# An entry of the first group moved into the attention stage before it, and gate work re-ordered in the last group

## The edit

A new class `Lead` holds the entry of group 0: `y` (8 matmuls with Wo for one tile) and `turned` (8 transposes) on PE, `sums` (+ x), `enter` (+ bo, statistics) and `entered` (h) on DVE, `deviation` (square root) and `copied` (hT) on ACT, `load` on SP. Its tiles lie in two buffers that now live through the whole kernel: `wide`, which is `Qblk[0]` in the attention stage and then cT, x, x1 and h, and `even`, which is `cw[0]` and then `hT`. In group 7 of the attention stage each engine runs its part of the entry between its own steps, in the two banks of `ps_kv`. SP loads `cT` and `x` of group 0 when the scores of group 6 are done, and those of group 1 when `x1` is. The fast stage passes over y0, y1, t0, t1. In the fallback branch a small stage does the same.

The setup of the initial states goes from DVE to POOL; ACT no longer waits for it, but for the last DVE instruction (`weighed`). In the last group, steps of the gate change places on DVE, ACT, PE and SP. Core of the diff:

```diff
+class Lead:
...
+    def load(self, sp):
+        sp.dma_start(self.cT, self.a["c_scr"][0]).then_inc(self.c_in.sem, 16)
+        sp.dma_start(self.xs, self.a["x_lb"][0].rearrange("p t d -> p t d")).then_inc(self.x_in.sem, 16)
+        sp.wait_ge(self.x1_done.sem, self.x1_done.at(0, 1))
+        sp.dma_start(self.cT, self.a["c_scr"][1]).then_inc(self.c_in.sem, 16)
...
+    def turned(self, pe):
+        pe.wait_ge(self.h_done.sem, self.h_done.at(0, 1))
+        for j in range(TT):
+            pe.wait_ge(*self.ring.free(0, f"t{j}"))
...
+    def sums(self, dve):
+        ring = self.ring
+        dve.wait_ge(self.x_in.sem, self.x_in.at(0, 16))
+        for j in range(TT):
+            dve.wait_ge(*ring.full(0, f"y{j}"))
...

 attend_window_phase
@@ sync
             rounds(sp, NG, load, 1)
+            sp.wait_ge(s_ps.sem, s_ps.at(NG - 2, PAIRS))
+            lead.load(sp)
@@ gpsimd
             m.start(pool)
+            lead.start(pool)
@@ vector, group
                 softmax(t, 3)
+                if last:
+                    lead.sums(dve)
                 weights(t, 3)
+                if last:
+                    lead.enter(dve)
+                    lead.entered(dve)
@@ tensor, group
                 scores(t, 3)
+                if last:
+                    lead.y(pe, 0)
                 turn(t, 1)
                 context(t, 0)
+                if last:
+                    lead.y(pe, 1)
                 turn(t, 2)
...
                 turn(t, 3)
+                if last:
+                    lead.turned(pe)
                 context(t, 3)
@@ scalar, group
                 context(t, 2)
+                if last:
+                    lead.deviation(act)
                 turned(t, 3)
+                if last:
+                    lead.copied(act)
                 context(t, 3)

 fast_phase
@@ sync
-            load(FIRST)
-            load(FIRST.next())
...
-            for g in range(4):
+            for g in range(NG - 1):
                 gate_store(g)
             store(LAST)
@@ gpsimd: the memsets and copies of win0, wout0, wrow0, own0, which were DVE's
@@ vector
-            enter(FIRST)
-            entered(FIRST)
+            front.skip_reads(dve, "dve", 0, "y0", "y1")
@@ vector, last group (- where it was, + where it is)
                 maxima(i, ch, 0)
-                    gate_stats(0)
                 leave(t.prev(), i)
                 causal_products(i, 0)
+                    gate_stats(0)
                 normalise(t, ch, 0)
+                    gate_rows(0)
+                    gate_stats(1)
                 step_weights(i, ch, 0)
-                    gate_rows(0)
...
                 maxima(i, ch, 1)
-                    gate_stats(1)
+                    gate_rows(1)
                 normalise(t, ch, 1)
+                    gate_stats(2)
                 step_weights(i, ch, 1)
-                    gate_rows(1)
                 exponents(i, ch, 1)
                 weights(t, ch, 1)
+                    gate_rows(2)
@@ vector, after it
-            gate_stats(2)
             causal_products(NG, 1)
-            gate_rows(2)
@@ tensor, last group
                 blocks(i, back, "go0", KC, [(kt[:, g, :], atT[:, 1, g, :]) for g in by_g])
+                    gate_turn(0)
                 blocks(i, back, "so1", KC, [(wout[:, g, :], v[:, g, halves[0]]) for g in by_g])
-                    gate_turn(0)
                     gate_score(0)
@@ tensor, tail
-            for g in range(5, NG):
-                gate_turn(g)
-                gate_score(g)
+            gate_turn(5)
+            gate_turn(6)
+            gate_score(5)
+            gate_turn(7)
+            gate_score(6)
+            gate_score(7)
@@ scalar, last group
                 row_exponentials(i, 0)
+                    gate_deviation(0)
                 take(i, "to0", atT[:, 1])
-                    gate_deviation(0)
+                    gate_deviation(1)
+                    gate_copy(0)
-                    gate_copy(0)
                 row_exponentials(i, 1)
                 take(i, "to1", atT[:, 1])
-                    gate_deviation(1)
                 take(i, "vt1", vt[1][:])
+                    gate_deviation(2)
                 take(i, "wo", wrow[:])
+                    gate_copy(2)
                 exponentials(i, 1)
-                    gate_copy(2)
@@ scalar, tail
-            gate_deviation(2)
             take(NG, "o1", oT[:, :, P:2 * P])
-            for g in range(4, NG - 1):
-                gate_copy(g)
+            gate_copy(4)
+            gate_copy(5)
             gate_deviation(3)
+            gate_copy(6)
             gate_copy(NG - 1)
```

## The computation

```
x1 = x + xattn(layernorm(x), ctx)      # sampled cross attention: 16 heads, 5 samples a head
     K, V = ctx Wk, ctx Wv;  Q = h Wq;  offsets = Q Woff
     sk, sv = linear interpolation of K, V at position (token + offset)
     xattn = softmax(Q . sk) sv, then Wo, + bo
x2 = x1 + attn(layernorm(x1))          # recurrent: chunks of 16 tokens, states W_in, W_out
     q, k, v = short_conv(h Wq), ...; lr = softplus(h Wlr)
     for each chunk: read the states, write them, two softmax steps on them
out = x2 + expert[argmax(layernorm(x2) gate)] (layernorm(x2))
```

## Baseline

| | us |
|---|---|
| median of three runs | 1219.58 |
| the runs | 1213.76, 1219.58, 1223.68 |
| the profiled execution | 1217.85 |
| its span, first to last instruction | 1216.1 |
| span of stage 2 (attention), about | 115.5 to 483 |
| span of stage 3 (fast), about | 483.5 to 1087 |
| busy PE, DVE, ACT, POOL | 1061.4, 813.3, 494.7, 320.2 |

### Its profile

The page is one execution under the profiler, slowest core; times in us unless marked ns, Lnnn a source line. Parts: engine busy times, 40 slices in busy tenths (PEclk is TensorE's granted clock), DMA queues, the critical chain, the costliest instruction groups (busy, mean ns, idle before and its releaser), DMA issues. The chain is left out here.

```text
span 1216.1 us, 18598 instructions
## 1 busy us (share of the span) xinstructions
PE 1061.4 (87%) x6220; PEld 787.6 (65%) x6220; DVE 813.3 (67%) x1592; ACT 494.7 (41%) x954; POOL 320.2 (26%) x265
## 2 busy tenths in 40 slices
PE   5993999999999963698999999999999987875997
PEld 4883566666666652477878776968696876763443
DVE  4565286778778883357888787979688876633332
ACT  1220255776676774134444443434252534310110
POOL 0344376677577662000000000000000000011553
PEclk9997898989889975788999999999899987765999
DMA  4281410222021000100010101010010031046541
GB/s 153 87 333 59 82 42 1 59 58 57 2 58 35 18 18 32 56 1 35 1 53 1 53 2 54 1 53 2 2 53 1 18 105 70 36 159 261 158 144 58
DMA packets 59924, 75.12 MB, mean 62 GB/s; under 512 B 37758, under 2 KB 42302, under 8 KB 57792
## 3 DMA queue, kind: packets, MB, share of 16 engines
q1 hardware_dynamic: 52384, 53.05, 13.7%
q0 software_dynamic: 5152, 12.59, 3.2%
q10 hardware_dynamic: 2304, 8.39, 1.7%
HBM read 56.71 MB, written 22.81 MB: 65 GB/s over the span
## 5 line engine op out<-in xcount | busy, mean ns | idle before, releaser
L1196 POOL COPY fw_x<-fw_x 128x1024 f32<-128x1024 f32 x8 | 8.3, 1040 | 536.0 <-DMA xh_scr<-fw_x 502.4
L556 POOL TENSOR_TENSOR aw_wtent<-aw_tent,aw_e 128x1760 f32<-128x1760 f32 x32 | 100.7, 3145 | 114.1 <-DVE aw_e L552 114.1
L745 PE MATMUL aw_psum_kv<-all_xWv,aw_c 128*128 128x512 f32 x256 | 124.6, 633 | 0.0
L528 POOL TENSOR_TENSOR aw_tent<-all_const,all_ix 128x1760 f32<-128x1760 f32 x32 | 100.6, 3145 | 5.1 <-POOL aw_wtent L556 4.6
L851 ACT ACTIVATE aw_cT<-aw_psum_av 32x256 f32<-32x256 f32 x128 | 80.5, 629 | 38.7 <-PE aw_psum_av L774 37.6
L733 PE MATMUL aw_psum_kv<-aw_c,all_xWk 128*128 128x352 f32 x256 | 81.6, 474 | 9.5 <-POOL aw_A L632 9.5
L2020 PE MATMUL ex_psum_y<-ex_We,ex_gT 128*128 x184 | 85.0, 607 | 0.0
L745 PEld LDWEIGHTS aw_psum_kv<-all_xWv,aw_c 128*128 128x128 f32 x256 | 49.4, 203 | 52.9 <-issue 51.1
L539 DVE TENSOR_TENSOR aw_prod<-aw_tent,aw_psum_s 128x1760 f32<-128x1760 f32 x32 | 63.5, 1984 | 23.8 <-ACT aw_tent L534 17.3
L1510 PE MATMUL fw_psum_front<-all_xWo,fw_cT 128*128 128x512 f32 x128 | 66.0, 666 | 11.7 <-DMA fw_cT<-c_scr 11.4
L733 PEld LDWEIGHTS aw_psum_kv<-aw_c,all_xWk 128*128 128x128 f32 x256 | 49.0, 196 | 35.2 <-POOL aw_A L632 9.6
(11 more groups left out here) (265 smaller groups left out, 2256.7 us busy)
## 6 DMA issues: line engine op xcount, KB each, us to landing
ex_We<-expert SPq DMA_DIRECT2D x1, 8192.0 KB, 22.4
aw_craw<-ctx SPq DMA_DIRECT2D x8, 704.0 KB, 4.8
xh_scr<-fw_x SPq DMA_DIRECT2D x10, 512.0 KB, 3.6
pj_x<-x_tok SPq DMA_DIRECT2D x8, 512.0 KB, 3.6
q_scr<-pj_QT ACTq DMA_DIRECT2D x8, 512.0 KB, 2.9
aw_Qb<-q_scr SPq DMA_DIRECT2D x32, 128.0 KB, 3.4
c_scr<-aw_cT ACTq DMA_DIRECT2D x8, 512.0 KB, 2.7
fw_cT<-c_scr SPq DMA_DIRECT2D x8, 512.0 KB, 4.8
```

Of the source, the lines that this page charges most:

```text
L528: return nc.gpsimd.tensor_tensor(self.tent[r][:], bc(rows, 1, self.nu * NK), bc(ix, 2, self.wr), ALU.subtract)
L556: return eng.tensor_tensor(self.wtent[:], self.tent[r][:], bc(self.e[:].rearrange("p u k -> p (u k)"), 2, self.wr), ALU.mult)
L745: mm = nc.tensor.matmul(ps_kv[:, j % 2, :], rows, Wv[:, c, :], start=(c == 0), stop=(c == KC - 1))
```

## Timing with the edit

New time over old: 0.9895, so faster.

| | before | changed |
|---|---|---|
| median, us | 1219.3 (8 runs) | 1205.4 (8 runs) |
| all runs, us | 1213.8 to 1223.7 | 1196.7 to 1211.2 |
| the profiled execution, its span | 1217.85, 1216.1 | 1205.31, 1203.1 |
| mean clock of TensorE | 0.904 | 0.913 |

The changed kernel takes 0.9895 of the time of before, 95% interval 0.9872 to 0.9918: 12.8 us less (13.9 by the medians). The forecast was 1202, with a range of 1195 to 1211. The value lies in the range, 3.4 us above the forecast.

What follows compares the result with a forecast made beforehand. Stages stand in a row with barriers between, so each stage's length counts in full. The terms -23.8 + 4.1 + 1.1 + 0.5 + 0 + 2.8 - 2.0 gave -17.3 us, so 1202 us from the 1219.58 median; range 1195 to 1211.

Steps and rivals of the forecast that it cites:

- (a): Head of the fast stage: group 0's entry taken out, q2 starting about 0.6 us in; -23.8 us (-24.3 to -21.1).
- (b): Attention group 7: y0, y1 fit holes, but transposes ahead of context(3) delay it, the store and the barrier; +4.1 us.
- (c): Head of the fast stage: the first two projections now fall in TensorE's half-clock cold start; +1.1 us (0.5 to 2).
- (d): Head of the attention stage: GpSimd raises 11 more counters before memsets that TensorE awaits; +0.5 us (0 to 0.7).
- (e): Head of the fast stage: GpSimd's four memsets and 16 copies, at most 23.4 us, ready for group 0; 0 us.
- (f): Last group: moved gate statistics delay normalise(0), while an earlier gate copy helps the turned softmax; +2.8 us (0 to 4.8).
- (g): Tail: turns ahead of scores cover waits for ScalarE's copies, one more turn at full clock; -2.0 us (-6.8 to -0.5).
- signs that would have shown the forecast wrong: The stretch from 463 us to q2 shrinking by less than 15 us, or the last group giving up over 5 us.
- The queues pay more: Group 7 and gate: low clock, y0 and y1 overrun holes, +8 for +4.1, +4.8 for +2.8; 1208 us, chance 0.17.
- Fewer holes, higher clock: Group 7 and tail: filled holes keep TensorE's clock high, +2 for +4.1, -5 for -2.0; 1197 us, chance 0.13.
- The change does not do what it says: Group 0: waits for GpSimd's setup or counters take back some 8 us of the gain; 1210 us, chance 0.08.
- Other side: Group 0's projections and first steps: TensorE's clock stays low for about 45 us, costing 22; 1224 us, chance 0.02.

Runs made afterwards that it cites:

- e9_context_first: Changed kernel with both loops written out, group 7's lead transposes moved behind context(3), root and copies later too; 1176.2 us, 0.9687 of the kernel before.
- e12_turn0_late: Changed kernel with both loops written out, gate_turn(0) put back behind si1 and so1 in TensorE's list; 1185.8 us, 0.9757 of the kernel before.
- e4_gate_only: Kernel before with only the moves of the gate's work (last group, tail), without the moved entry; 1212.2 us, 0.9961 of the kernel before.
- e3_setup_on_vector: Changed kernel with the setup of initial states (four memsets, 16 copies) back on VectorE; 1209.9 us, 0.9948 of the kernel before.
- e8_before_pad42: Kernel before with 42 never-run instructions added to TensorE's list in the fallback branch; 1222.3 us, 1.0055 of the kernel before.

## Afterwards

### Why the forecast was nearly right, step by step

(a) **Entry out, -23.8.** Right: from VectorE's first operation to q2 24.43 us before, 0.66 after, so -23.8. The path through ScalarE's counters cost nothing that can be seen.

(b) **Entry in group 7, +4.1.** Right in size and mechanism: `context(3)` is 4.95 us later than in the earlier trace rows, 0.92 of it inherited, so +4.0; e9_context_first takes this off by order alone. The root follows the load of its table at once, 475.22 + 1.28 and 476.52. The Trainium skill, "ScalarE: Activation LUTs", section "What ACT_TABLE_LOAD costs", has a drain beside the load; no run here shows it.

(c) **Cold start, +1.1.** Right: from q2 to the last projection 26.94 us before (507.94 to 534.88), 28.03 after (488.99 to 517.02): +1.1.

(d) **Head of the attention stage, +0.5.** Too small: GpSimd's first memset is 1.05 us later (118.25 and 117.20), 0.19 of it from the stage before. +0.9. It is the term of the counters, 0.05 us each, which measured more like 0.08.

(e) **Setup on GpSimd, 0.** Right, and not near the edge: 491.21 to 496.6 us, 5.4 us. The bound of 23.4 us came from rows of larger forms; the small copies took 0.19 to 0.29 us, and a memset of 512 columns 0.52 us, where the same form took 1.68 in the earlier trace rows (why was not looked into). Left on VectorE it would have cost 4.25 us ahead of q2.

(f) **Gate in the last group, +2.8.** (Its parts as listed add up to 2.9.) It was +0.2 at the projection of group 7. By the table: `gate_stats(0)` +2.7 (forecast 2.9), `stats(2)` +1.4 (from `ti1`, +1.17, to the product 1029.49, +2.58; forecast 1.5), the copy ahead of the exponentials -1.9 (2.58 to 0.66; forecast 1.9). The step that failed is the middle one, a net +0.4 for the overflow of `rows(0)` and `stats(1)` and the table load; measured -1.5. The products si1 and so1 took 1.16 and 1.06 us where the kernel before had 1.88 and 1.92 at the low clock. That is 1.6 us of the 1.9. The transposes that now stand ahead of them go together with this in nine traces of nine (see e12_turn0_late), which the forecast had not reckoned with; by what mechanism is open.

(g) **Tail, -2.0.** It was -3.2 (from the projection to the next stage 28.50 us before, 25.28 after; e4_gate_only has 23.05, so the size is good to some 2 us). The waits are as forecast, 1.18 us before score(7) for 1.4, plus one of 0.80 before turn(7) that I had not seen. More work stood at full clock: score(5) took 1.95 us, 3.58 in the earlier trace rows.
```profile
1061.58 1.95 PE L1739 MATMUL fw_psum_front<-fw_Wg,all_even 128*128 128x8 f32 x16
1064.33 1.79 PE L1728 MATMUL fw_psum_front<-all_const,fw_e 128*128 128x128 f32 x8 [0.80 <-DVE fw_e L1539]
1065.91 3.42 PE L1739 MATMUL fw_psum_front<-fw_Wg,all_even 128*128 128x8 f32 x16
1070.51 3.58 PE L1739 MATMUL fw_psum_front<-fw_Wg,all_even 128*128 128x8 f32 x16 [1.18 <-ACT all_even L1904]
```

The terms measured: -23.8 + 4.0 + 1.1 + 0.9 + 0 + 0.2 - 3.2 = **-20.8 us**, where the forecast had -17.3. To this come **+7.5 us** at the two jumps back, for which the forecast had no term, and the 0.5 us of scatter from group 0 to 1. The sum, -12.8, agrees with the spans (-13.0). So the forecast is as close as it is because two errors of opposite sign stand against each other: 3.5 us too little gain in the terms, mostly in (f) and (g), and the 7.5 us of the jumps, which it left out. Of the signs that would have shown the forecast wrong, none came: the stretch from `turn(2)` to q2 shrank from 44.7 to 24.8 us, and the last group gave up 0.2 us.

**The rivals.** "The queues pay more" (1208): no, both holes held. "Fewer holes, higher clock" (1197): partly, in the tail and at si1, about 3 us (1.2 and 1.9). "The change does not do what it says" (1210) foresaw a loss of 8 us and named group 0's waits; a loss of about that size came, with another cause, in groups 3 and 5. "Other side": the clock was low for some 6 us from q2 on, as forecast. The rule of the Trainium skill, "TensorE: Matmul & The Clock Gate", Part 1, that activity lifts the clock from a low resting state fits q2 (clock 0.54 from 489 to 495 us) and doesn't explain the low stretches of the attention stage, which begin while TensorE is busy for 3.69 of 4 us.

### What to carry to other kernels

When code is added or removed on an engine, compare the periods of the loops behind it, also of those that the change doesn't touch: a second idle time, marked "issue", among the first instructions after a jump is the sign, and moving the code by some instructions or writing the loop out is the test (here 6 us for moving, 8 to 18 us for writing out). A step laid into an engine's queue costs what stands behind it: lay it behind the last instruction that the barrier waits for, even where the hole ahead of it looks free. A median over runs that scatter by 12 us can't show a term of 3 us; the distance between two events of one trace can, if it is short. Over the last group the same code differed by 1.6 us from trace to trace (turned softmax at 49.01 and 47.41), so compare several traces before giving a term of that size a cause.

### What the runs showed of the hardware that I had not expected

- A jump back of the fast stage's loop costs TensorE 1.5 to 2.1 us of idle time, and in some kernels once more 2.0 to 2.9 us soon after (after one matmul of the transposes in the changed kernel and e3_setup_on_vector, after seven matmuls in e8_before_pad42). With the low clock after it, one jump cost 1.7 to 7.9 us. That the second idle time stands where a 16 KB piece of instructions ends, and that the packets of queue q8 are TensorE's, is inferred from times, not shown by a name.
- Instructions that never run change the time: 16 of them by -5.7 us in one kernel, 42 by +5 to +7 us in another, 62 by nothing that could be measured.
- The clock of TensorE falls to 0.50 in short stretches in the midst of busy work, 3.3 us each in the attention stage. The places differ between traces but come back in several (13th and 17th pair, or 13th and 25th). The 12 us over which the runs of one kernel are spread go with the mean clock: the kernel before took 1210.1 us at 0.912 and 1220.5 at 0.901. What sets the places was not found.
